# The tail of a recommendation network: eight row tiles through a chain of stages, in place of two halves of 512 rows

## What was changed

The tail works on tiles of 128 rows with rows on the partitions. Per tile `measure` makes three banks of 128x512, with the superposed vector as the stationary operand and the matrix as the moving one. Its amplitude, the output of the layer norm and the hidden row are each transposed on TensorE (`turn_amp`, `turn_z`, `turn_h1`) to be the stationary operand of the next product (`post`, `top`, `last_top`). The layer norm takes its sums along the free axis by `bn_stats` and `bn_aggr`; its parameters lie along the free axis too and come by a broadcast load from a small HBM tensor that is written earlier. The part of W_top1 that stems from r_x is added on TensorE by four matmuls per tile; the last product with W_top3 is one VectorE instruction. In each round the tail's stages stand at different tiles: `measure` at x, `post` at x-1, `top` at x-2, `last_top` at x-3; VectorE and ScalarE interleave them by a written-out list with pieces 12 to 15. Five tiles, not four, are turned before the tail begins, and no superposed vector goes through HBM. Every tile's y is stored by itself.

```diff
--- before.py
+++ after.py
-def sup_view(m):
-
-    return m.h[:, 1, :].rearrange("p (b a c r) -> p b a c r", a=2, b=2, c=C)
+def sup_view(m, x):
+
+    place = m.h[:, 0, 0:2048] if x == ROWS else m.h[:, 1, bass.ts(x if x < ROWS else x - KEPT, 2048)]
+    return place.rearrange("p (b a c r) -> p b a c r", a=2, b=2, c=C)
+
...
+def row_of(m, name, columns):
+
+    at = (PARAM[name] - PARAM["post_b"]) * P
+    return m.raw.rearrange("p a w -> p (a w)")[:, at:at + columns]
...
+AMP_BANK, TOP_BANK, LAST_BANK = 3, 4, 5
+NEXT_TURN = {0: 5, 4: 6}
+ROW_COLUMNS = PARAM["tiny"] - PARAM["post_b"]
...
+    for x in range(TILES):
+        half, r = divmod(x, TILES // 2)
+        sp.wait_ge(s.y_done, x + 1)
+        sp.dma_start(io.y[half, bass.ts(r, P)].rearrange("(p k) -> p k", k=1), m.y[:, x:x + 1]).then_inc(s.y_stored, 16)
+    sp.wait_ge(s.y_stored, 16 * TILES)
 
 
...
+    def measure(x, outs):
+        if outs == (0, 1):
+            pe.wait_ge(s.sup_lo, 2 * (x + 1))
+            if x:
+                pe.wait_ge(s.mr_done, x)
+            else:
+                pe.wait_ge(s.lo_done, (LATE_PAIR + M_AT + 2) * 2)
+                pe.wait_ge(s.r_done, I_TILES - 1)
+                pe.wait_ge(s.i_out, I_TILES - 1)
+        elif x:
+            pe.wait_ge(s.amp_sq, x)
+        for out in outs:
+            parts = (((0, 0),), ((1, 1),), ((0, 1), (1, 0)))[out]
+            for n, (ri, mat) in enumerate(parts):
+                for c in range(C):
+                    st = [sup_view(m, x)[:, part, ri, c, :] for part in range(2)]
+                    last = product(nc, bank(m, out), st, matrix(m, 2 + mat, c, slice(0, D)),
+                                   n == 0 and c == 0, n == len(parts) - 1 and c == C - 1)
+        last.then_inc(s.mr_ready if outs == (0, 1) else s.measured, 1)
+
+    def turn_rows(b, rows):
+
+        for c in range(C):
+            last = nc.tensor.transpose(bank(m, b)[:, bass.ts(c, P)], rows[:, bass.ts(c, P)], m.table[:, :])
+        return last
...
+    def turn_amp(x):
+        pe.wait_ge(s.amp_root, x + 1)
+        if x:
...
+        turn_rows(AMP_BANK, m.amp[:, x % 2, :]).then_inc(s.amp_turned, 1)
...
+    def turn_z(x):
+        pe.wait_ge(s.z_gelu, x + 1)
...
+        turn_rows(TOP_BANK, m.z).then_inc(s.z_turned, 1)
...
+    def turn_h1(x):
+        pe.wait_ge(s.h1_done, x + 1)
...
+        turn_rows(LAST_BANK, m.h1).then_inc(s.h1_turned, 1)
+
+    def post(x):
...
         pe.wait_ge(s.lo_done, (LATE_PAIR + M_AT + 3) * 2)
+        pe.wait_ge(s.amp_lo, x + 1)
+        for c in range(C):
+            st = [m.amp_t[:, part, bass.ts(c, P)] for part in range(2)]
+            last = product(nc, bank(m, AMP_BANK), st, matrix(m, 0, c, slice(0, D)), c == 0, c == C - 1)
+        last.then_inc(s.posted, 1)
+
+    def top(x):
+        pe.wait_ge(s.lo_done, (LATE_PAIR + M_AT + 4) * 2)
+        pe.wait_ge(s.z_lo, x + 1)
+        pe.wait_ge(s.x_part_loaded, 16 * (x + 1))
+        for c in range(C):
+            st = [m.z_t[:, part, bass.ts(c, P)] for part in range(2)]
+            product(nc, bank(m, TOP_BANK), st, matrix(m, 1, c, slice(0, D)), c == 0, False)
+        for c in range(C):
+            last = nc.tensor.matmul(bank(m, TOP_BANK)[:, bass.ts(c, P)], m.x_part[:, c, :], m.table[:, :],
+                                    start=False, stop=c == C - 1)
+        last.then_inc(s.topped, 1)
+
+    def last_top(x):
         pe.wait_ge(s.lo_done, (LATE_PAIR + M_AT + 4) * 2 + 1)
+        pe.wait_ge(s.h1_lo, x + 1)
+        for c in range(C):
+            st = [m.h1_t[:, part, bass.ts(c, P)] for part in range(2)]
+            mv = [m.top2[:, part, bass.ts(c, 256)] for part in range(2)]
+            last = product(nc, bank(m, LAST_BANK)[:, 0:256], st, mv, c == 0, c == C - 1)
+        last.then_inc(s.h2_ready, 1)
...
-    measure(0)
-    post(0)
-    for x in range(KEPT, TILES - 1):
-        turn(x)
-    top(0)
-    turn(TILES - 1)
-    for part in (measure, post, top):
-        part(1)
+    for x in range(TILES - 1):
+        measure(x, (0, 1))
+        of_tiles((turn_amp, turn_z, turn_h1), x - 1, x - 2, x - 3)
+        measure(x, (2,))
+        of_tiles((post, top, last_top), x - 1, x - 2, x - 3)
+        if x in NEXT_TURN:
+            turn(NEXT_TURN[x])
+    x = TILES - 1
+    of_tiles((turn_amp, turn_z, turn_h1), x - 1, x - 2, x - 3)
+    of_tiles((post, top, last_top), x - 1, x - 2, x - 3)
+    turn(x)
+    measure(x, (0, 1))
+    measure(x, (2,))
+    for x in range(TILES, TILES + 3):
+        of_tiles((turn_h1, turn_z), x - 3, x - 2)
+        of_tiles((last_top, top), x - 3, x - 2)
+        of_tiles((turn_amp, post), x - 1, x - 1)
 
 
...
+    def measure_r(x):
+        act.wait_ge(s.mr_ready, x + 1)
+        if x >= 2:
+            act.wait_ge(s.amp_turned, x - 1)
+        nc.scalar.copy(m.amp[:, x % 2, :], bank(m, 1)).then_inc(s.misi_out, 1)
+        act.wait_ge(s.mr_done, x + 1)
+        nc.scalar.activation(m.amp[:, x % 2, :], m.amp[:, x % 2, :], ACT.Square).then_inc(s.mr_sq, 1)
+
+    def measure_i(x):
+        act.wait_ge(s.measured, x + 1)
+        nc.scalar.activation(bank(m, 2), bank(m, 2), ACT.Square).then_inc(s.mi_sq, 1)
+
+    def amplitude(x):
+        act.wait_ge(s.amp_sq, x + 1)
+        nc.scalar.activation(m.amp[:, x % 2, :], m.amp[:, x % 2, :], ACT.Sqrt).then_inc(s.amp_root, 1)
...
+    def gelu(x):
+        act.wait_ge(s.z_scaled, x + 1)
+        nc.scalar.activation(m.z, m.z, ACT.Gelu).then_inc(s.z_gelu, 1)
+
+    def z_hi(x):
+        act.wait_ge(s.z_turned, x + 1)
+        nc.scalar.copy(m.z_t[:, 0, :], bank(m, TOP_BANK)).then_inc(s.z_hi, 1)
+
+    def hidden(x):
+        act.wait_ge(s.topped, x + 1)
+        nc.scalar.activation(m.h1, bank(m, TOP_BANK), ACT.Relu).then_inc(s.h1_done, 1)
...
+    def measure_r(x):
+        a = m.amp[:, x % 2, :]
+        dve.wait_ge(s.misi_out, x + 1)
+        nc.vector.tensor_tensor(a, bank(m, 0), a, ALU.subtract).then_inc(s.mr_done, 1)
+
+    def amp_squared(x):
+        a = m.amp[:, x % 2, :]
+        dve.wait_ge(s.mr_sq, x + 1)
+        dve.wait_ge(s.mi_sq, x + 1)
+        nc.vector.tensor_tensor(a, a, bank(m, 2), ALU.add).then_inc(s.amp_sq, 1)
+
+    def amp_lo(x):
+        dve.wait_ge(s.amp_hi, x + 1)
+        nc.vector.tensor_tensor(m.amp_t[:, 1, :], bank(m, AMP_BANK), m.amp_t[:, 0, :].bitcast(F32), ALU.subtract).then_inc(s.amp_lo, 1)
+
+    def normalise(x):
+
+        z = bank(m, AMP_BANK)
+        dve.wait_ge(s.posted, x + 1)
+        if x == 0:
+            dve.wait_ge(s.rows_loaded, 16)
+        nc.vector.tensor_tensor(z, z, row_of(m, "post_b", D), ALU.add).then_inc(s.z_pre, 1)
+        dve.wait_ge(s.z_pre, x + 1)
+        nc.vector.bn_stats(m.stats, z).then_inc(s.z_stats, 1)
+        dve.wait_ge(s.z_stats, x + 1)
+        nc.vector.bn_aggr(m.moments, m.stats).then_inc(s.z_moments, 1)
+        dve.wait_ge(s.z_moments, x + 1)
+        nc.vector.tensor_scalar(m.moments[:, 1:2], m.moments[:, 1:2], 0.0, LN_EPS, ALU.max, ALU.add).then_inc(s.z_var, 1)
+
+    def scale(x):
+        z = bank(m, AMP_BANK)
+        if x:
+            dve.wait_ge(s.z_turned, x)
+        nc.vector.scalar_tensor_tensor(out=m.z, in0=z, scalar=m.moments[:, 0:1], in1=row_of(m, "post_g", D), op0=ALU.subtract,
+                                       op1=ALU.mult).then_inc(s.z_centred, 1)
+        dve.wait_ge(s.z_std, x + 1)
+        nc.vector.reciprocal(m.rstd_out, m.rstd_out).then_inc(s.z_rstd, 1)
+        dve.wait_ge(s.z_centred, x + 1)
+        dve.wait_ge(s.z_rstd, x + 1)
+        nc.vector.scalar_tensor_tensor(out=m.z, in0=m.z, scalar=m.rstd_out, in1=row_of(m, "post_be", D), op0=ALU.mult,
+                                       op1=ALU.add).then_inc(s.z_scaled, 1)
+
+    def z_lo(x):
+        dve.wait_ge(s.z_hi, x + 1)
+        nc.vector.tensor_tensor(m.z_t[:, 1, :], bank(m, TOP_BANK), m.z_t[:, 0, :].bitcast(F32), ALU.subtract).then_inc(s.z_lo, 1)
+
+    def h1_lo(x):
+        dve.wait_ge(s.h1_hi, x + 1)
+        nc.vector.tensor_tensor(m.h1_t[:, 1, :], bank(m, LAST_BANK), m.h1_t[:, 0, :].bitcast(F32), ALU.subtract).then_inc(s.h1_lo, 1)
+
+    def result(x):
+        h2 = bank(m, LAST_BANK)[:, 0:256]
+        dve.wait_ge(s.h2_ready, x + 1)
+        nc.vector.tensor_tensor(h2, h2, row_of(m, "top2", 256), ALU.add).then_inc(s.h2_done, 1)
+        dve.wait_ge(s.h2_done, x + 1)
+        nc.vector.scalar_tensor_tensor(out=h2, in0=h2, scalar=0.0, in1=row_of(m, "w3", 256), op0=ALU.max, op1=ALU.mult,
+                                       accum_out=m.y[:, x:x + 1]).then_inc(s.y_done, 1)
...
-        over_part(y, part, k)
+    measure_r(1)
+
+    amp_squared(1)
+    normalise(0)
+    directions(13)
+    scale(0)
+    superpose(12)
+    add_up(12)
+    amp_lo(1)
+    z_lo(0)
+    measure_r(2)
+    compare(13)
+
...
+    amp_squared(6)
+    normalise(5)
     superpose(15)
     add_up(15)
-    for x in range(KEPT, TILES - 1):
-        sup_lo(x)
+    scale(5)
+    result(3)
+    of_tiles((amp_lo, z_lo, h1_lo), 6, 5, 4)
     invert_norm(7)
-    for k in range(4):
-        top(0, k)
     sup_lo(7)
```

(392 more changed lines are left out.)

44 lines of the change are left out of this document (6 added, 38 removed).

## The program it belongs to

```python
...
        f = jnp.cos(phase) * strength[..., None]
        sup_r = jnp.einsum('bijd,bjd->bd', f, R)
        sup_i = jnp.einsum('bijd,bjd->bd', f, I)
        norm = jnp.sqrt(jnp.sum(sup_r ** 2 + sup_i ** 2, axis=-1, keepdims=True) + 1e-08)
        sup_r = sup_r / norm
        sup_i = sup_i / norm
        mr = sup_r @ meas_Mr.T - sup_i @ meas_Mi.T
        mi = sup_r @ meas_Mi.T + sup_i @ meas_Mr.T
        amp = jnp.sqrt(mr ** 2 + mi ** 2)
        out = jax.nn.gelu(_ln(amp @ post_W.T + post_b, post_g, post_be), approximate=False)
        return out
...
    h = jnp.concatenate([z, r_x], axis=1)
    h = jnp.maximum(h @ W_top1 + b_top1, 0.0)
    h = jnp.maximum(h @ W_top2 + b_top2, 0.0)
    y = h @ W_top3
    return y
```

## The kernel as it stood

| | us |
|---|---|
| median of 3 runs | 3172.56 |
| profiled execution, own time | 3174.34 |
| its span in the trace | 3172.7 |
| TensorE (PE) matmul busy | 2964.2 |
| VectorE (DVE) busy | 1679.4 |
| ScalarE (ACT) busy | 1196.2 |

### Profiler output for the unedited kernel

The page is one execution under the profiler, slowest core; times in us unless marked ns, Lnnn a source line. Parts: engine busy times, 40 slices in busy tenths (PEclk is TensorE's granted clock), DMA queues, the critical chain, the costliest instruction groups (busy, mean ns, idle before and its releaser), DMA issues. The chain is left out here.

```text
span 3172.7 us, 37934 instructions
## 1 busy us (share of the span) xinstructions
PE 2964.2 (93%) x14288; PEld 2484.5 (78%) x14288; DVE 1679.4 (53%) x2010; ACT 1196.2 (38%) x1491; POOL 291.4 (9%) x339
## 2 busy tenths in 40 slices
PE   5999999999999999999999999899999999887266
PEld 4888888888888888888788788889998887776154
DVE  3337344333336544332366566656756339998843
ACT  2325222532225422532122222445445335665522
POOL 4000001000000001001000000123232100000000
PEclk9999999999999999999999999999999999998688
DMA  4223234454322234354532332454554565663100
GB/s 135 94 92 106 93 133 147 138 193 140 111 93 93 94 119 151 133 183 148 158 94 54 87 88 55 132 143 127 156 158 133 196 208 196 214 221 101 59 15 7
DMA packets 252069, 396.34 MB, mean 125 GB/s; under 512 B 16146, under 2 KB 180274, under 8 KB 251940
## 3 DMA queue, kind: packets, MB, share of 16 engines
...
## 5 line engine op out<-in xcount | busy, mean ns | idle before, releaser
L162 DVE TENSOR_TENSOR ws<-raw,ws 128x1024 fp32r<-128x1024 f32 x272 | 322.4, 1222 | 754.8 <-ACT ws L157 754.5
L157 ACT CAST ws<-raw 128x1024 fp32r<-128x1024 f32 x272 | 273.9, 1052 | 832.5 <-PE acc L392 777.3
L390 PE MATMUL acc<-x,ws 128*128 128x512 f32 x1152 | 449.8, 390 | 33.1 <-DVE ws L162 33.1
L392 PE MATMUL acc<-x,ws 128*128 128x512 f32 x1152 | 448.6, 389 | 0.0
L391 PE MATMUL acc<-x,ws 128*128 128x512 f32 x1152 | 448.6, 389 | 0.0
L390 PE MATMUL acc<-h,ws 128*128 128x512 f32 x1024 | 399.2, 390 | 0.0
L392 PE MATMUL acc<-h,ws 128*128 128x512 f32 x1024 | 398.4, 389 | 0.0
L391 PE MATMUL acc<-h,ws 128*128 128x512 f32 x1024 | 398.3, 389 | 0.0
L390 PE MATMUL acc<-h,x 128*128 128x512 f32 x656 | 268.1, 409 | 77.3 <-DVE h L1630 31.1
L390 PEld LDWEIGHTS acc<-x,ws 128*128 128x128 f32 x1152 | 216.6, 188 | 78.5 <-issue 33.5
L391 PE MATMUL acc<-h,x 128*128 128x512 f32 x656 | 262.6, 400 | 0.0
...
## 6 DMA issues: line engine op xcount, KB each, us to landing
...
h<-s_scr SPq DMA_DIRECT2D x256, 256.0 KB, 5.2
s_scr<-tmp POOLq DMA_DIRECT2D x128, 256.0 KB, 3.7
...
```

The lines of the kernel that those rows point to most:

```text
L157: nc.scalar.copy(dst[0], m.raw[:, k, :]).then_inc(s.hi_done, 1)
L162: nc.vector.tensor_tensor(dst[1], m.raw[:, k, :], dst[0].bitcast(F32), ALU.subtract).then_inc(s.lo_done, 1)
L390: nc.tensor.matmul(out, stationary[0], moving[0], start=start, stop=False)
L392: return nc.tensor.matmul(out, stationary[1], moving[0], start=False, stop=stop)
```

## A guess before measuring

The order of the work, not an engine, was taken to bound the kernel where the change acts. Last piece at 3037 us plus 72 us behind it gave 3109 us in the span, 3110 us as time, range 3085 to 3142.

## On the chip

The edit saved 1.5% of the run time.

The kernel after took 3125.62 us (median of 4 runs, 3123.41 to 3126.6) against 3173.15 us before on the same chip: ratio 0.9846, 95% interval 0.9829 to 0.9863, 1.5% faster, some 49 us. It was forecast at 3110 us, within 3085 to 3142. The profiled execution took 3123.41 us, its span is 3121.4 us, 51.3 us shorter than before's 3172.7.

A forecast was written before the change was run, and what follows sets the result against it.

The forecast's parts named there:

- Before: VectorE sets the pace up to the last piece, a serial tail follows: Old kernel: VectorE limits until about 3031 us, busy 43.97 of 50 us; then some 141 us of serial work.
- The last piece summed at about 3037 us: End of the pieces: VectorE gets a little more to do, so the last sum comes at about 3037 us.
- 9 us more work on VectorE: Before the last sum: about 58 passes, 40 us, replace half 0's measure and post, 31 us: +9.
- 7.9 us less waiting for a store of a superposed vector to HBM: Before the last sum: the wait for storing a superposed vector, 7.9 us, goes away.
- some new waits: Before the last sum: new waits between engines, given no size of their own.
- the 58 passes of the forecast: VectorE, tiles 0 to 6: about 58 passes of 128x512 at 0.69 us done by the last sum, 40 us.
- 72 us behind the last piece: After the last sum: only tile 7 is serial; its stages, table loads, slow clock and earlier tiles' last stages sum to 72 us.
- a half-speed clock and the last stages of earlier tiles: Behind the last piece: half-speed clock and last stages of tiles 5 and 6 ahead of tile 7 cost 18 us.
- 22 us of TensorE a tile: TensorE in the tail: matmuls 18 us and 16 transposes 4 us, so 22 us a tile, and it keeps up.
- the 4 us for the transposes: TensorE, each tile: 16 transposes, put at 4 us.
- Slower, if each round costs the sum of its waits at half the clock: Tail rounds: in-order engines wait every stage, PE at half clock, 44 us a tile, until about 3220 us; slower 0.04.
- Three table loads of ScalarE, 1.28 us each, behind the last piece: Tile 7's serial part: three loads of ScalarE's tables at 1.28 us each, 4 us.

## Looking back

### Why the prediction was right, and where it missed

**The main cause: the work left behind the last piece shrank from 140.2 to 66.5 us, since the tail of tiles 0 to 6 now runs beside the pieces on a TensorE that had stood idle there.** A piece is one of the 16 parts from which VectorE and ScalarE make the superposed vectors; tile 7 needs the last one. TensorE's busy time behind the last piece fell from 106.3 to 43.5 us, while over the whole tail it rose by 6.0 us. With the same operations, and only pieces 14 and 15 put ahead of the rounds of the tail that stood between them, the kernel took 3166.8 us, against 3125.6 us with them interleaved and some 3173 to 3175 us before the change. So five sixths of the gain (1.28 of 1.54 points) hang on the interleaving, and 0.26 points are the net of everything else in the new tail. The cut into tiles is what makes this order possible; the old operations in such an order were not tried.

**In part luck.** The forecast was 3037 us for the last piece and 72 us behind it, 3109 us in the span. Measured were 3054.9 and 66.5 us, 3121.4 us. The first is 17.9 us too early and the second 5.5 us too long, so a part of the miss is hidden in the total, and the terms of the second part cancel among themselves too.

**Before: VectorE sets the pace up to the last piece, a serial tail follows.** Right. After the change VectorE still sets it in the main: with the cosines of the last four pieces worked out on 8 of 256 columns VectorE had 21.6 us less work, the last piece came 14.7 us earlier and the time was 3111.9 us.

**The last piece summed at about 3037 us.** This step missed: it came at 3054.9 us, 22.4 us later than before (3032.5 us) instead of 5. The prediction had 9 us more work on VectorE, 7.9 us less waiting for a store of a superposed vector to HBM, and "some new waits", for which its 3037 us leave 4 us. Measured from the end of piece 11's cosines to the last piece's sum were 12.7 us more work and 6.6 us more idle time; the other 3.2 us were there before that stretch, and the traces at hand do not say whether the change made them. The work: the 58 passes of the forecast are there (58 instructions of the new tail on 128x512, 40.4 us), but six passes of 256 columns for the result (2.6 us) and 20 small instructions of the layer norm and the result (0.14 to 0.18 us each, 3.2 us) come on top, against 30.5 us of the old tail's instructions. That is 15.7 us in sum; the busy time rose by less, since in the traces an instruction of VectorE often begins before the one ahead of it has ended. The idle time: the 7.9 us were the length of the store on the chain, and VectorE stood still for only 3.4 us of it, so there was less to gain than forecast. And each round brings waits for ScalarE in VectorE's fixed list, 8.1 us for the squares of the products alone. With the parking in HBM cut to a sixteenth of its bytes the kernel before took 3173.4 us against 3175.1 us, no measurable difference; the rest of that way was not taken out by itself.

**72 us behind the last piece.** Measured were 66.5 us. Norm, turn and cut of tile 7 were put at 9 us, and a half-speed clock and the last stages of earlier tiles at 18 us, 27 us in all; measured were 21.5 us. Of these 15.0 went by until measure began, with TensorE at products of tiles 4 to 6 from 3056.6 to 3067.2 us, and 6.5 us with tile 7's amplitude ready and the other engines at tiles 5 and 6. The granted clock was 0.85 up to 3070 us, 1.00 (2.4 GHz) from there to 3100 us, then 0.83 and, from 3110 us on, 0.53. Measure took 11.2 us (11 forecast); square, sum and root 2.5 us with a table load in it (3 and 1.3 forecast); turn, cut and post 5.2 us (5); layer norm and gelu 4.1 us (6); turn, cut and `top` 8.1 us, with the last product of tile 6 in it (7); turn, cut and last product 5.4 us (5). Result and store took 8.5 us, not 4: from the last result to the end alone 7.6 us went by.

**22 us of TensorE a tile.** Two too much: with pieces 14 and 15 put first, TensorE was busy without a break behind them, and from the turn of one amplitude to the turn of the next 20.0 us went by at a clock of 1.00. The term that was too large is the 4 us for the transposes: the three turns of a round took 1.3 us and the matmuls of the r_x part 0.9 us, which leaves 17.8 us for the products, forecast at 18.

**Slower, if each round costs the sum of its waits at half the clock.** It did not come: the last three rounds beside the pieces took 19.5 to 22.8 us each, and not 44, TensorE was busy 49.6 of 50 us from 3000 to 3050 us, and the granted clock up to the last piece rose from 0.71 to 0.88. The 3220 us of this rival do not follow from its own figures either: eight tiles at 44 us are 352 us, and from 2905 us on, where the tail begins, they would end at 3257 us. The Trainium skill, "TensorE: Matmul & The Clock Gate", Part 1: The HAM clock gate, says that the default is the throttled clock and that activity releases it; the trace agrees, since the clock was 0.71 with TensorE busy 56.6 of 146.1 us and 0.88 with it busy 125.5 of 165.3 us. By itself this brought no time behind the last piece, where the mean clock is 0.86 in both kernels.

**Three table loads of ScalarE, 1.28 us each, behind the last piece.** Their length was right, their number on the path was not: four ran there, and one of them lies on the chain, the one ahead of the amplitude's root.

```profile
3061.11 1.28 ACT L1443 ACT_TABLE_LOAD   x1
...
3072.30 1.28 ACT L1481 ACT_TABLE_LOAD   x1
...
3081.70 1.28 ACT L1469 ACT_TABLE_LOAD   x1
...
3097.39 1.28 ACT L1481 ACT_TABLE_LOAD   x1
```

After the one ahead of the norm's root the vector was scaled by 3064.1 us, and TensorE came to turn it only at 3067.2 us. The one at 3072.3 us, for tile 6's gelu, ran while TensorE was at tile 7's measure. The last one ran while VectorE scaled the tile, and the gelu began at 3098.77 us, right after VectorE. The Trainium skill, "ScalarE: Activation LUTs", What ACT_TABLE_LOAD costs, gives 1283 ns for the load and about 2.66 us in all for a switch. The trace has the first number but not the second: the load at 3081.70 us began 0.02 us after the activation before it ended, and the root began at 3082.99 us. The measured 1.29 us decides.
